# Edge layer 1 in plain fp32 on two 64-row halves of the TensorE array, in place of an fp32r split

**Profile.** One profiled execution on the slowest core, in us unless ns is written; L12 is line 12 of the kernel. 1 busy time (PEld: TensorE's weight loads), 2 busy tenths in 40 slices (PEclk: granted clock), 3 DMA queues, 4 the chain that ended last, 5 costly groups with the idle time before them and its releaser, 6 DMA issues. The chain is left out here.

```text
span 1793.1 us, 35812 instructions
## 1 busy us (share of the span) xinstructions
PE 1570.9 (88%) x11528; PEld 1316.4 (73%) x11529; DVE 1311.8 (73%) x2331; ACT 1055.1 (59%) x1413; POOL 1083.0 (60%) x1023
## 2 busy tenths in 40 slices
PE   0299999999999999999999994999820999999896
PEld 0288888888888888888888882666620889888785
DVE  8388888888888888888888882567643666675664
ACT  4388888888888888888888871232200334433332
POOL 4377777777777777777777750055552355454454
PEclk9999999999999999999999996999955999999998
DMA  7665665656556566565665644244223355655554
GB/s 234 180 160 150 155 157 149 161 151 156 155 150 162 150 156 155 150 162 149 158 154 151 160 109 144 83 146 165 87 98 131 83 107 85 127 103 93 99 114 64
DMA packets 136025, 246.71 MB, mean 138 GB/s; under 512 B 21636, under 2 KB 92679, under 8 KB 135978
## 3 DMA queue, kind: packets, MB, share of 16 engines
q0 software_dynamic: 59136, 131.08, 30.5%
q1 hardware_dynamic: 63912, 100.26, 21.2%
q10 hardware_dynamic: 12932, 14.85, 2.6%
HBM read 200.74 MB, written 45.36 MB: 137 GB/s over the span
## 5 line engine op out<-in xcount | busy, mean ns | idle before, releaser
L332 POOL DMA_INDIRECT edge_ghs<-scaled_h,edge_src x784 | 759.7, 969 | 246.9 <-issue 238.2
L560 PE MATMUL edge_p<-edge_w2f,edge_hid 128*128 128x256 f32 x1568 | 354.6, 379 | 0.0
L560 PEld LDWEIGHTS edge_p<-edge_w2f,edge_hid 128*128 128x128 f32 x1568 | 298.2, 190 | 49.6 <-issue 0.3
L1189 POOL DMA_INDIRECT out<-exp_y,exp_index x116 | 194.8, 1679 | 226.3 <-DVE exp_y L1296 192.2
L439 DVE SCALAR_TENSOR_TENSOR edge_p<-edge_p,edge_ghs 128x1024 f32<-128x1024 f32 x196 | 241.5, 1232 | 114.5 <-ACT edge_p L360 114.5
L360 ACT ACTIVATE edge_p<-edge_p 128x1024 f32<-128x1024 f32 x196 | 197.6, 1008 | 173.7 <-PE edge_p L564 105.1
L446 DVE TENSOR_TENSOR edge_mlo<-edge_p,edge_mhi 128x1024 f16<-128x1024 f32 x196 | 239.0, 1219 | 12.2 <-ACT edge_mhi L366 11.9
L539 PE MATMUL edge_p<-edge_xs,edge_w1hi 128*128 128x512 f32 x392 | 171.5, 438 | 77.6 <-DVE edge_xs L426 76.2
L562 PE MATMUL edge_p<-edge_w2hi,edge_hhi 128*128 128x256 f32 x784 | 238.7, 305 | 0.0
L564 PE MATMUL edge_p<-edge_w2hi,edge_hlo 128*128 128x256 f32 x784 | 220.8, 282 | 0.0
L563 PE MATMUL edge_p<-edge_w2lo,edge_hhi 128*128 128x256 f32 x784 | 220.1, 281 | 0.0
(11 more groups left out here) (198 smaller groups left out, 3362.2 us busy)
## 6 DMA issues: line engine op xcount, KB each, us to landing
edge_x<-in_rbf SPq DMA_DIRECT2D x196, 256.0 KB
exp_rows<-lists SPq DMA_DIRECT2D x30, 520.0 KB, 4.2
edge_ghs<-scaled_h,edge_src POOLq DMA_INDIRECT x784, 2.8
norm_x<-in_x SPq DMA_DIRECT2D x7, 896.0 KB, 11.2
scaled_h<-norm_h ACTq DMA_DIRECT2D x7, 896.0 KB, 4.0
node_x<-in_x SPq DMA_DIRECT2D x7, 896.0 KB, 5.5
node_h<-scaled_h SPq DMA_DIRECT2D x7, 896.0 KB, 9.9
out<-node_x SPq DMA_DIRECT2D x7, 896.0 KB, 4.3
```

The lines of the kernel that those rows point to most:

```text
L332: nc.gpsimd.indirect_dma_start(out=ghs[u][:, t, :], out_offset=None, in_=scaled_h, in_offset=bass.IndirectOffsetOnAxis(ap=src[:, column:co ...
L560: last = mm(out, hid[:, c, edge], w2f[:, c, :], start=False, stop=end)
L1189: nc.gpsimd.indirect_dma_start(out=out, out_offset=bass.IndirectOffsetOnAxis(ap=index[:, t:t + 1], axis=0), in_=y[:, t, :], in_offset=None ...
```

**Timings so far.**

- time, median of 3: 1796.6 us (1793.23 to 1800.22)
- the profiled execution: 1794.84 us, its span 1793.1 us
- granted TensorE clock, mean: 0.954
- PE busy: 1570.9 us, 88%
- PE weight load busy: 1316.4 us, 73%
- DVE busy: 1311.8 us, 73%
- ACT busy: 1055.1 us, 59%
- POOL busy: 1083.0 us, 60%

**Computes.**

```python
gate = sigmoid(silu(rbf @ W1 + b1) @ W2 + b2)      # rbf (100000, 64), W1 (64, 256), W2 (256, 256)
msg  = gate * h[src]                               # h = layernorm(x), (6250, 256)
aggr = segment_sum(msg, dst, num_segments=6250)    # dst is sorted
```

**Patch.** W1 and the inputs are no longer split. The two copies of the 64 input rows stay in SBUF partitions 0 to 63 and 64 to 127 in fp32; the first 128 columns of W1 lie in partitions 0 to 63, the last 128 in partitions 64 to 127. Layer 1 is one fp32 matmul with a contraction of 64 for each chunk of features, the first on rows 0 to 63 of the array, the second on rows 64 to 127, each into its own PSUM bank. ScalarE's rounding and VectorE's subtraction of the inputs go, and the next load of inputs waits for layer 1 instead of for the subtraction.

```diff
-        w1f = a.sb("w1f", [P, D])
-        w1hi, w1lo = a.sb("w1hi", [P, D], F32R), a.sb("w1lo", [P, D], F32R)
+        w1f = a.sb("w1f", [P, P])
...
-            sp.dma_start(w1f[0:NRBF, :], w1).then_inc(consts_in, 16)
-            sp.dma_start(w1f[NRBF:P, :], w1).then_inc(consts_in, 16)
+            sp.dma_start(w1f[0:NRBF, :], w1[:, 0:P]).then_inc(consts_in, 16)
+            sp.dma_start(w1f[NRBF:P, :], w1[:, P:D]).then_inc(consts_in, 16)
...
             def load(q, u, first):
                 if not first:
-                    sp.wait_ge(x_split, 2 * q - 2)
+                    sp.wait_ge(l1_done, 2 * q - 2)
...
-            def round_x(k, u, first, loaded):
-                act.wait_ge(x_in[(u // 2) % 2], loaded)
-                if not first:
-                    act.wait_ge(l1_done, k - 1)
-                part = xr[(u // 2) % 2][:, (u % 2) * SUP:(u % 2 + 1) * SUP]
-                nc.scalar.activation(xs[u % 2][:], part, ACT.Copy).then_inc(xhi_done, 1)
...
-            split_weight(nc.vector, chain, w1hi[:], w1lo[:], w1f[:])
             split_weight(nc.vector, chain, w2hi[:], w2lo[:], w2f[:])
...
-            def split_x(k, u):
-                dve.wait_ge(xhi_done, k + 1)
-                part = xr[(u // 2) % 2][:, (u % 2) * SUP:(u % 2 + 1) * SUP]
-                nc.vector.tensor_tensor(xs[u % 2][NRBF:P, :], part[NRBF:P, :], xs[u % 2][NRBF:P, :].bitcast(F32),
-                                        ALU.subtract).then_inc(x_split, 1)
...
-            def layer1(k, u, first, nth):
-                pe.wait_ge(x_split, k + 1)
+            def layer1(k, u, first, nth, loaded):
+                pe.wait_ge(x_in[(u // 2) % 2], loaded)
                 if not first and u % 2 == 0:
                     pe.wait_ge(lo_done, nth)
                 elif not first:
                     pe.wait_ge(silu_done, k)
                 for c in range(DC):
-                    cols = slice(c * P, (c + 1) * P)
-                    mm(p1[:, c, :], w1hi[:, cols], xs[u % 2][:], start=True, stop=False)
-                    last = mm(p1[:, c, :], w1lo[:, cols], xs[u % 2][:], start=False, stop=True)
+                    half = slice(c * NRBF, (c + 1) * NRBF)
+                    last = mm(p1[:, c, :], w1f[half, :], xr[(u // 2) % 2][half, (u % 2) * SUP:(u % 2 + 1) * SUP],
+                              start=True, stop=True)
                 last.then_inc(l1_done, 1)
```

More of the change, by code:

```diff
@@ L254, in edges @@
         xr = [a.sb(f"x{i}", [P, 2 * SUP]) for i in range(2)]
-        xs = [a.sb(f"xs{i}", [P, SUP], F32R) for i in range(2)]
         hid = a.sb("hid", [P, DC, SUP])
@@ L272, in edges @@
         weights_split = a.sem("weights_split")
-        x_split = a.sem("x_split")
         l1_done = a.sem("l1_done")
@@ L289, in edges @@
         extra_added = a.sem("extra_added")
-        xhi_done = a.sem("xhi_done")
         prep = a.sem("prep")
@@ L366, in round_msg, with step @@
                 nc.scalar.activation(mhi[u][:], p2[u % 2][:].rearrange("p t d -> p (t d)"), ACT.Copy).then_inc(mhi_done, 1)
-            def round_x(k, u, first, loaded):
-                act.wait_ge(x_in[(u // 2) % 2], loaded)
-                if not first:
-                    act.wait_ge(l1_done, k - 1)
-                part = xr[(u // 2) % 2][:, (u % 2) * SUP:(u % 2 + 1) * SUP]
-                nc.scalar.activation(xs[u % 2][:], part, ACT.Copy).then_inc(xhi_done, 1)
-            def step(k, u, start, loaded):
-                if loaded is not None:
-                    round_x(k + 1, (u + 1) % 4, start < 1, loaded)
+            def step(k, u, start):
                 silu(k, u % 2, start < 2)
@@ L384, in step @@
                     tanh(k - 1, (u - 1) % 2)
-            round_x(0, 0, True, 32)
             for k in range(8):
-                step(k, k % 4, k, 32 * ((k + 1) // 4 + 1))
+                step(k, k % 4, k)
             with act.Fori(2, NS // 4 - 1) as i:
                 for u in range(4):
-                    step(i * 4 + u, u, 8, i * 32 + (64 if u == 3 else 32))
+                    step(i * 4 + u, u, 8)
             for k in range(NS - 4, NS):
-                step(k, k % 4, 8, 32 * ((k + 1) // 4 + 1) if k + 1 < NS else None)
+                step(k, k % 4, 8)
             round_msg(NS - 2, (NS - 2) % 4, False)
@@ L486, in extra, with step @@
                         dve.wait_ge(extra_added, before + j + 1)
-            def step(k, u, start, filled, nth, ahead=True):
-                if ahead:
-                    split_x(k + 1, (u + 1) % 4)
+            def step(k, u, start, filled, nth):
                 if start >= 2:
@@ L505, in fills @@
                 return 16 * ST * (s // 4 + 1)
-            split_x(0, 0)
             for k in range(8):
@@ L513, in _ @@
             for k in range(NS - 4, NS):
-                step(k, k % 4, 8, fills(k - 1), (k + 1) // 2, k + 1 < NS)
+                step(k, k % 4, 8, fills(k - 1), (k + 1) // 2)
             low_msg(NS - 2, (NS - 2) % 4, False)
@@ L589, in extra, with step @@
                     pe.wait_ge(extra_added, before + word // PACK)
-            def step(k, u, start, nth):
-                layer1(k, u, start < 1, nth)
+            def step(k, u, start, nth, loaded):
+                layer1(k, u, start < 1, nth, loaded)
                 if start >= 1:
@@ L602, in _ @@
             for k in range(8):
-                step(k, k % 4, k, k // 2)
+                step(k, k % 4, k, k // 2, 32 * (k // 4 + 1))
             with pe.Fori(2, NS // 4) as i:
                 for u in range(4):
-                    step(i * 4 + u, u, 8, i * 2 + u // 2)
+                    step(i * 4 + u, u, 8, i * 2 + u // 2, i * 32 + 32)
             layer2(NS - 1, (NS - 1) % 4, False, NS // 2)
```

**Outcome.** Run time went up by 1.4%.

| | before | after |
|---|---|---|
| time, median of 4 | 1798.41 us (1793.23 to 1802.5) | 1822.38 us (1819.91 to 1824.04) |
| ratio, with its 95% interval | | 1.014 (1.0123 to 1.0157) |
| span of the profiled execution | 1793.1 us | 1821.4 us |
| granted TensorE clock, mean | 0.954 | 0.956 |
| PE busy | 1570.9 us | 1593.8 us |

The kernel became slower: by 24 us in the medians, by 1.4% in the ratio, whose interval is clear of 1. The forecast was 72 us slower. In seven more executions of the kernel before, run beside the first experiments, the median was 1795.44 us, so the step is 24 to 27 us.

A forecast was written before the change was run, and what follows sets the result against it. TensorE was taken to bound the edge stage: layer 1 goes from 1.02 to 1.39 us (1.29 + 0.1), +0.37 us times 196 = +72 us, less about 1 us at the start. Forecast 1868 us, slower, range 1785 to 1950 us.

The forecast's parts named there:

- TensorE bounds the edge stage, and relief of VectorE and ScalarE gives nothing: Edge stage: TensorE busy 200.00 of 200.00 us; dropping a 689 ns subtraction and 622 ns rounding per superblock returns next to nothing.
- An fp32 matmul of 512 columns is two records of 0.43 us: New layer 1: each matmul about 0.86 us, scaled from layer 2's 0.216 us records of 256 columns.
- The two halves overlap only in part, three steps of 0.43 us in place of two: New layer 1: with in-order starts, only second A and first B records overlap, giving 1.29 us a superblock.
- the term of 1.29 us: New layer 1's streaming on TensorE per superblock, 3 x 0.43 us, with the two halves partly overlapped.
- 0.1 us for changing the form of the array: Layer 1, each superblock: allowance estimated from the 0.08 us by which the old layer 1's first step is longer.
- About 1 us back from the shorter start: Before the edge stage: no longer splitting the weights and the first columns returns about 1 us.
- The way to the other side: Layer 1's halves overlap entirely, 0.86 to 0.95 us, kernel faster at about 1777 us; chance of faster 0.16.

The follow-up runs named there:

- the first experiments: Changed kernel with layer 1's two matmuls issued twice in a row, 1985.77 us; changed kernel with both matmuls on rows 0 to 63, 1985.8 us.

**Why the prediction was wrong.**

The main cause of the measured 24 us: the new layer 1 holds TensorE 0.14 us longer in each of the 196 superblocks (27 us by the traces, 24 us by the medians), because it makes the array change its form, from matmuls on 128 rows to matmuls on 64 and back, at about 0.10 us a change, and the streaming it saves is less than that. A record is one matmul line of the trace; an fp32 matmul leaves two, an fp32r one leaves one. The whole sum from runs and rows:

| layer 1 on TensorE, one superblock | before | after |
|---|---|---|
| streaming | 4 fp32r records, about 0.235 us each, 0.94 us | 2 pairs of fp32 records, 0.43 us each, 0.86 us |
| first step longer than the others | 0.08 us | about 0.10 us |
| two changes of the array's form | none | 0.20 us |
| sum | 1.02 us | 1.16 us |

- **TensorE bounds the edge stage, and relief of VectorE and ScalarE gives nothing: right.** TensorE was busy 200.00 of 200.00 us in the stage before and after. (VectorE had 14.7% of that stretch to spare before, not quite the 15% that the prediction gave it.) With TensorE's part of the change alone, and the rounding and the subtraction still made, the kernel took 1821.13 us, against 1822.38 us with all of it.
- **An fp32 matmul of 512 columns is two records of 0.43 us: right.** It was worked out from the 0.216 us of the records of 256 columns. With layer 1 on all 128 rows in fp32 the four records took 1.80 us up to the bias that follows, and with layer 1 issued twice in a row the inner steps were 0.42 and 0.43 us.
- **The two halves overlap only in part, three steps of 0.43 us in place of two: wrong, and this is the step that failed.** The prediction took it that the four records start in the order of the program, half A twice and then half B twice, so that only the second and the third could be side by side. They ran as two pairs. The kernel that issued the matmuls of one half twice and then those of the other half twice also ran in pairs, at 1991.5 us where starts in strict order would have given about 2239 us. With both matmuls on one half, where nothing can overlap, the kernel took 1985.8 us against 1822.38 us. So the term of 1.29 us was 0.86 us, and 196 x 0.43 = 84 us of the forecast vanished.
- **0.1 us for changing the form of the array: right in kind, too small.** The prediction read this price from the first step of the old layer 1, which is 0.08 us longer than the others; but no change of form takes place there, and with layer 1 on all 128 rows that longer first step is still there. The sum allowed 0.1 us for all that is not streaming; it is 0.30 us: 0.20 us for the two changes and 0.10 us for the first step. The 0.20 us rests on a pair of kernels with the same work on TensorE otherwise, four fp32 records on 64 rows against four on 128 rows, 1985.8 against 1947.44 us, or 38.4 / 196 = 0.196 us, from one execution each. A small 64-row matmul put into the kernel before cost 0.24 us a superblock, of which one 0.03 us step is its own. This error, 196 x 0.20 = 39 us, offset half of the other: +72 - 84 + 39 = +27 us. That the forecast had the right direction, and that the measured time lies inside its range, is owed in part to this luck: with the overlap corrected alone, its own sum would have come out 12 us faster.
- **About 1 us back from the shorter start: not borne out.** The first layer 1 started 0.65 us earlier (75.52 against 76.17 us), but the second, which waits for ScalarE's SiLU of the first, started 0.73 us later (80.39 against 79.66 us), and the first low one-hot record 1.3 us later.
- **The way to the other side was the right mechanism with the wrong end.** It had the halves overlap entirely and the kernel come out faster, at 1777 us, a time that the stated range, from 1785 us, left out. The overlap is what came true; the price of the changes of form turned its sign. The Trainium skill, "TensorEngine Tiling (Array Packing)", section "Key Properties", says that changing the tiling mode drains TensorE, and that tiles load and multiply in parallel. The traces agree with both, and put the whole price of a change at about 0.10 us.

If the two changes of form were shared by four or more superblocks, the changed kernel should be faster than the one before. This is an estimate from the table (0.96 us and a share of the 0.20 us, against 1.02 us). It was not tried: layer 1's output takes both of its PSUM banks at each superblock.

**What to carry to other kernels.**

Where two matmuls with a contraction of 64 alternate with matmuls of 128 rows, count about 0.2 us, as measured here, for going to the halves and back, and put enough 64-row work between the two changes to pay for it; here 0.86 us of streaming for 0.94 us did not. Where one engine was busy through the whole stage, work taken off two others brought nothing (1821.13 us with it kept, 1822.38 us without), and the forecast is the sum of that engine's steps alone, read from the starts of its records. A range of outcomes that hangs on whether two things overlap is better split into cases, each with all of its overheads, than averaged.

**What the runs showed of the hardware.**

- Two 64-row fp32 matmuls on different halves of the array overlap completely: where layer 1 was issued twice, a pair of records stepped by 0.43 us, the same as a single record, and the four-record sequence on one half (2.03 us from the one-hot matmul ahead to the bias behind) shrinks to 1.19 us on two.
- The order of the program did not matter for that within eight records: four of one half and then four of the other also ran as four pairs (1991.5 against 1985.8 us). The Trainium skill, "TensorE: Matmul & The Clock Gate", section "The mechanism", has matmuls start and end strictly in program order. The eight records here can't have kept the order in which the kernel file issues them, since records of one half follow each other at 0.43 us, and the bias matmul behind them would have started seven such steps after the first record, where the trace has four.
- A change from 128 rows to 64, or back, costs about 0.10 us: for the two 0.196 us from the times of a pair of kernels (0.22 us from their edge stages), and steps of 0.13 us in place of 0.03 us around a small bf16 matmul. The same price was seen with one-hot matmuls in f16 ahead and fp32, fp32r or bf16 behind.
- Weights were not loaded ahead across a change of form. The bias matmul is the first on 128 rows behind layer 1. In the changed kernel its weight load starts with it, at 604.34 us:

```profile
603.28 0.30 PEld L517 LDWEIGHTS edge_p<-edge_x,edge_w1f 64*128 64x128 f32 x4
604.34 0.11 PEld L530 LDWEIGHTS edge_p<-edge_b2parts,edge_one 128*128 128x128 bf16 x2 [0.76 <-issue]
```

  With layer 1 on all 128 rows it starts at 603.34 us, 0.43 us ahead of the bias matmul at 603.77 us, beside the last record of layer 1:

```profile
603.34 0.10 PEld L530 LDWEIGHTS edge_p<-edge_b2parts,edge_one 128*128 128x128 bf16 x1 [0.24 <-issue]
```

  Which part of the 0.10 us a change is this lost overlap, and which is a wait for the matmuls ahead, no run here separates.
